# A Flamingo gated layer on one core: order of the weight loads and splits, queue of the first unit, place of the constants, and extra identity products in the prologue

**Profiler page.** How to read it: one execution, slowest core, us unless ns; L and a number is a source line. 1 busy time by engine, 2 the same in 40 slices (tenths; PEclk the granted TensorE clock), 3 DMA queues, 4 the chain that set the end, 5 groups by cost and what they waited for, 6 DMA issues and landing times.

```text
span 583.8 us, 17874 instructions
## 1 busy us (share of the span) xinstructions
PE 545.2 (93%) x5099; PEld 495.8 (85%) x5100; DVE 431.8 (74%) x1369; ACT 435.0 (75%) x1630; POOL 315.7 (54%) x604
## 2 busy tenths in 40 slices
PE   2898999999999999999999999999889999999991
PEld 1787999999999999999999999998777877788870
DVE  3587788887778888778888778877756657656676
ACT  1587888898888989888898888988745665555550
POOL 4505834556464564646456464553555755557762
PEclk9999999999999999999999999999999999999996
DMA  7330001010010100001010020000032323254486
GB/s 222 108 109 2 20 1 30 7 33 29 9 32 6 36 9 27 27 9 36 5 32 26 10 68 6 18 9 11 15 85 60 97 74 84 81 147 106 119 280 198
DMA packets 41197, 33.31 MB, mean 57 GB/s; under 512 B 5304, under 2 KB 37184, under 8 KB 41152
## 3 DMA queue, kind: packets, MB, share of 16 engines
q1 hardware_dynamic: 30864, 17.43, 11.4%
q0 software_dynamic: 4608, 9.51, 4.9%
q10 hardware_dynamic: 5680, 5.84, 3.3%
HBM read 19.03 MB, written 13.73 MB: 56 GB/s over the span
## 4 chain that ended last, share of the span: by engine, by line
PE 88%; ACT 4%; DVE 3%; issue 2%; DMA 2%; POOL 0%; POOLq 0%; SPq 0%; ACTq 0%; DVEq 0%
PE m L1047 10%; PE sa L1017 10%; PE m L1033 10%; PE m L993 9%; PE pj L924 9%; PE pj L926 7%; PE pj L925 7%; PE pj L1158 6%; ACT p_buf L737 2%; PE sa L924 2%; PE sb L924 2%; PE m L1133 2%; PE sb L926 2%; PE sb L925 2%; PE sa L926 2%
## 5 line engine op out<-in xcount | busy, mean ns | idle before, releaser
L737 ACT ACTIVATE p_buf<-sa,neg_maxa 128x128 f32<-128x128 f32 x256 | 92.4, 377 | 31.1 <-DVE neg_maxa L1411 31.1
L683 POOL DMA_INDIRECT results<-p_buf,places x80 | 77.8, 973 | 42.0 <-issue 21.6
L737 ACT ACTIVATE p_buf<-sb,neg_maxb 128x128 f32<-128x128 f32 x256 | 93.7, 381 | 0.0
L610 POOL DMA_INDIRECT sorted_rows<-rows,slot x64 | 66.1, 1033 | 34.0 <-issue 17.7
L747 ACT COPY pT_buf<-m 128x512 f32<-128x512 f32 x128 | 77.2, 604 | 2.5 <-PE m L1033 2.0
L660 POOL TENSOR_TENSOR p_buf<-p_buf,rdenb 128x512 f32<-128x512 f32 x31 | 40.4, 1304 | 70.9 <-DVE rdenb L1418 70.8
L1033 PE MATMUL m<-ident,p_buf 128*128 128x128 f32 x512 | 77.8, 275 | 0.8 <-ACT pT_buf L747 0.8
L1017 PE MATMUL sa<-qkT 64*128 64x128 f32 x512 | 66.8, 279 | 0.8 <-ACT p_buf L737 0.7
L1017 PE MATMUL sb<-qkT 64*128 64x128 f32 x512 | 66.9, 279 | 0.0
L1306 DVE COPY qkT<-pj 128x512 f32<-128x512 f32 x64 | 44.1, 689 | 30.7 <-PE pj L926 30.7
L993 PEld LDWEIGHTS m<-woT,oT 128*128 128x128 f32 x512 | 61.9, 191 | 4.2 <-ACT oT L751 1.9
(11 more groups left out here) (201 smaller groups left out, 1564.8 us busy)
## 6 DMA issues: line engine op xcount, KB each, us to landing
xt<-sorted_rows SPq DMA_DIRECT2D x64, 65.0 KB, 1.9
qkT<-results ACTq DMA_DIRECT2D x7, 512.0 KB, 5.2
x_in<-in_x SPq DMA_DIRECT2D x16, 128.0 KB, 2.2
c_in<-in_ctx SPq DMA_DIRECT2D x16, 128.0 KB, 2.3
out<-qkT ACTq DMA_DIRECT2D x8, 256.0 KB, 2.6
results<-p_buf,places POOLq DMA_INDIRECT x80, 2.5
sorted_rows<-pad_rows SPq DMA_DIRECT2D x2, 520.0 KB
sorted_rows<-pad_rows SPq DMA_DIRECT2D x16, 65.0 KB
```

Of the source, the lines that this page charges most:

```text
L610: nc.gpsimd.indirect_dma_start(sorted_rows[n], bass.IndirectOffsetOnAxis(slot[:, us, b, k:k + 1], axis=0), rows[:, us * UB + b, k, :], Non ...
L683: nc.gpsimd.indirect_dma_start(results, bass.IndirectOffsetOnAxis(places[:, r:r + 1], axis=0), y[:, r, :], None)\
L737: op = nc.scalar.activation(p_buf[:, c, place, i * P:(i + 1) * P], s_ps[o][c][:, i * P:(i + 1) * P], ACT.Exp, bias=neg_max[c][:, o, i:i + ...
```

**Starting point.**

| what | value |
|---|---|
| time, median of 3 runs | 584.02 us (584.0 to 586.38) |
| the profiled execution's own time | 585.68 us |
| span of the profile | 583.8 us |
| busy: TensorE matmul / weight load | 545.2 us (93%) / 495.8 us (85%) |
| busy: VectorE / ScalarE / GpSimd | 431.8 us (74%) / 435.0 us (75%) / 315.7 us (54%) |
| chain that ended last, by engine | TensorE 88%, ScalarE 4%, VectorE 3%, issue 2%, DMA 2% |

**Reference program.**

```python
x = x + tanh(g_xattn) * attention(layernorm(x), ctx, ctx)
#   qh = (query @ Wq.T) / 8, kh = (key @ Wk.T), vh = (value @ Wv.T), 16 heads of 64
#   out = softmax(qh kh^T) vh ; out @ Wo.T + bo
x = x + tanh(g_ffn) * ffn(layernorm(x))
#   logits = xt @ router_w.T ; the two largest give the experts and their shares
#   out += share_e * ((silu(xt @ w_gate[e]) * (xt @ w_up[e])) @ w_down[e])
```

**Patch.**

- SyncE's queue carries the half weights in the order Wq first half, Wk first half, Wq second half, Wk second half, then Wv, unit 1 and Wo. Unit 0 is loaded on ScalarE's queue, ahead of the small constants there.
- The splits follow the same order on TensorE, ScalarE and VectorE, with the QK parts 0 to 3 placed between them.
- GpSimd's constants wait until unit 0 is normalized.
- TensorE computes 6, 9 and 3 products of the identity with itself at three places; nothing reads their result.
- In the prologue of unit 1, two moves of QK parts on ScalarE go ahead of exponentials that they stood behind.

```diff
+WEIGHTS = [(0, 0), (1, 0), (0, 1), (1, 1), (2, 0), (2, 1)]
...
-        w_loaded = [sem(f"w{c}_loaded") for c in "qkvo"]
-        wq_half_loaded = sem("wq_half_loaded")
+        w_loaded = [sem(f"w{c}_loaded") for c in "vo"]
+        half_loaded = [[sem(f"w{c}_loaded{half}") for half in range(2)] for c in "qk"]
...
         @block.sync
-            by_chunk = Wq.rearrange("(c p) d -> p c d", p=P)
-            sp.dma_start(w_stage[0][:, 0:4, :], by_chunk[:, 0:4, :]).then_inc(wq_half_loaded, 16)
-            load(0, 0)
-            sp.dma_start(w_stage[0][:, 4:8, :], by_chunk[:, 4:8, :]).then_inc(w_loaded[0], 16)
-            sp.dma_start(w_stage[1], Wk.rearrange("(c p) d -> p c d", p=P)).then_inc(w_loaded[1], 16)
-            sp.dma_start(w_stage[3], Wo.rearrange("p (c d) -> p c d", d=P)).then_inc(w_loaded[3], 16)
-            sp.dma_start(w_stage[2], Wv.rearrange("(c p) d -> p c d", p=P)).then_inc(w_loaded[2], 16)
-            load(1, 1)
+            for w, half in WEIGHTS[:4]:
+                by_chunk = [Wq, Wk][w].rearrange("(c p) d -> p c d", p=P)
+                sp.dma_start(w_stage[w][:, 4 * half:4 * half + 4, :], by_chunk[:, 4 * half:4 * half + 4, :])\
+                  .then_inc(half_loaded[w][half], 16)
+            sp.dma_start(w_stage[2], Wv.rearrange("(c p) d -> p c d", p=P)).then_inc(w_loaded[0], 16)
+            load_unit(sp, 1, 1)
+            sp.dma_start(w_stage[3], Wo.rearrange("p (c d) -> p c d", d=P)).then_inc(w_loaded[1], 16)
...
         @block.gpsimd
             root_x(0)
+            pool.wait_ge(xn_ready, 1)
             nc.gpsimd.memset(ones[:, :], 1.0).then_inc(consts_ready, 1)
...
         @block.scalar
+            load_unit(act, 0, 0)
             act.dma_start(gates[:, 0:1], g_xattn.partition_broadcast(P)).then_inc(small_loaded, 16)
...
-            for half in range(2):
-                high_weights(0, half)
+            for w in range(2):
+                high_weights(w, 0)
             move("XT", 0, prologue_fill("XT", 0), 0)
-            for half in range(2):
-                high_weights(1, half)
+            move("QK", 0, prologue_fill("QK", 0), 0)
+            high_weights(0, 1)
             act.wait_ge(small_loaded, 64)
             nc.scalar.activation(tgates[:, :], gates[:, :], ACT.Tanh).then_inc(gates_ready, 1)
-            for k in range(0, 4, 2):
-                move("QK", k, prologue_fill("QK", k), 0)
+            high_weights(1, 1)
+            move("QK", 2, prologue_fill("QK", 2), 0)
...
+            move("QK", 0, prologue_fill("QK", 0, 1), 1)
             exps(1, 1, range(4), early=True)
-            move("QK", 0, prologue_fill("QK", 0, 1), 1)
+            move("QK", 2, prologue_fill("QK", 2, 1), 1)
             exps(1, 1, range(4, 8), early=True)
-            move("QK", 2, prologue_fill("QK", 2, 1), 1)
...
         @block.tensor
-            turn_weights(0)
+            def keep_busy(products):
+                for _ in range(products):
+                    nc.tensor.matmul(m_ps[1][:, 0:P], ident[:, :], ident[:, :], start=True, stop=True)
+
+            keep_busy(6)
+            turn_weights(0, [0])
+            keep_busy(9)
+            turn_weights(1, [0])
             fill("XT", 0, 0, prologue_fill("XT", 0), None)
-            turn_weights(1)
-            pe.wait_ge(w_moved, 4)
-            for k in range(4):
+            keep_busy(3)
+            pe.wait_ge(w_moved, 1)
+            fill("QK", 0, 0, prologue_fill("QK", 0), None)
+            turn_weights(0, [1])
+            pe.wait_ge(w_moved, 2)
+            fill("QK", 1, 0, prologue_fill("QK", 1), None)
+            turn_weights(1, [1])
+            for k in range(2, 4):
                 fill("QK", k, 0, prologue_fill("QK", k), None)
             turn_weights(2)
+            pe.wait_ge(w_moved, 3)
             scores(0, 0, 0, [prologue_fill("QK", k) for k in range(4)], early=True)
+            pe.wait_ge(w_moved, 4)
...
         @block.vector
             stats_x(0, 0, 16)
+            low_weights(0, 0)
             norm_x(0, 0)
-            for half in range(2):
-                low_weights(0, half)
+            low_weights(1, 0)
             move("XT", 0, prologue_fill("XT", 0), 0)
-            for half in range(2):
-                low_weights(1, half)
+            low_weights(0, 1)
+            move("QK", 1, prologue_fill("QK", 1), 0)
+            low_weights(1, 1)
+            move("QK", 3, prologue_fill("QK", 3), 0)
             stats_x(1, 1, 16)
             dve.wait_ge(small_loaded, 64)
             dve.wait_ge(gates_ready, 1)
             nc.vector.tensor_scalar(bo_t[:, :], bo_b[:, :], tgates[:, 0:1], None, ALU.mult).then_inc(bias_ready, 1)
-            for k in range(1, 4, 2):
-                move("QK", k, prologue_fill("QK", k), 0)
             for half in range(2):
                 low_weights(2, half)
             for c in range(2):
                 find_max(0, 0, c)
-            for k in range(5, 8, 2):
-                move("QK", k, prologue_fill("QK", k), 0)
+                move("QK", 5 + 2 * c, prologue_fill("QK", 5 + 2 * c), 0)
```

More of the change, by code:

```diff
@@ L396, in build, with load_unit @@
         ENDING, LAST = Body(NBODY - 2, ending=True), Body(NBODY - 1, last=True)
+        def load_unit(eng, u, par):
+            eng.dma_start(x_in[par][:, :, :], x[bass.ds(u * UB, UB)].rearrange("b t d -> t b d"))\
+               .then_inc(x_loaded[par], 16)
+            eng.dma_start(c_in[par][:, :, :], ctxt[bass.ds(u * UB, UB)].rearrange("b t d -> t b d"))\
+               .then_inc(c_loaded[par], 16)
         @block.sync
         def _(sp):
[L401 to L406, removed]
-            by_chunk = Wq.rearrange("(c p) d -> p c d", p=P)
-            sp.dma_start(w_stage[0][:, 0:4, :], by_chunk[:, 0:4, :]).then_inc(wq_half_loaded, 16)
-            load(0, 0)
-            sp.dma_start(w_stage[0][:, 4:8, :], by_chunk[:, 4:8, :]).then_inc(w_loaded[0], 16)
-            sp.dma_start(w_stage[1], Wk.rearrange("(c p) d -> p c d", p=P)).then_inc(w_loaded[1], 16)
-            sp.dma_start(w_stage[3], Wo.rearrange("p (c d) -> p c d", d=P)).then_inc(w_loaded[3], 16)
-            sp.dma_start(w_stage[2], Wv.rearrange("(c p) d -> p c d", p=P)).then_inc(w_loaded[2], 16)
-            load(1, 1)
+            for w, half in WEIGHTS[:4]:
[5 more added lines that the diff above has]
+            sp.dma_start(w_stage[3], Wo.rearrange("p (c d) -> p c d", d=P)).then_inc(w_loaded[1], 16)
             def load_expert(e):
@@ L425, in reload @@
                 sp.wait_ge(ctxT_taken, u - 1)
-                load(u, par)
+                load_unit(sp, u, par)
             for e in range(4):
@@ L704, in high_weights @@
             def high_weights(w, half):
-                act.wait_ge(w_full, 2 * w + half + 1)
+                act.wait_ge(w_full, WEIGHTS.index((w, half)) + 1)
                 nc.scalar.copy(w_hi[w][:, half * 512:half * 512 + 512], w_ps[w][half][:, :]).then_inc(w_hi_ready, 1)
@@ L911, in _, with turn_weights @@
             pe.wait_ge(ident_ready, 1)
-            def turn_weights(w):
-                for half in range(2):
-                    pe.wait_ge(wq_half_loaded if w == 0 and half == 0 else w_loaded[w], 16)
+            def turn_weights(w, halves=range(2)):
+                for half in halves:
+                    pe.wait_ge(half_loaded[w][half] if w < 2 else w_loaded[w - 2], 16)
                     for c in range(4):
@@ L1292, in low_weights @@
                 at = slice(half * 512, half * 512 + 512)
-                dve.wait_ge(w_hi_ready, 2 * w + half + 1)
+                dve.wait_ge(w_hi_ready, WEIGHTS.index((w, half)) + 1)
                 nc.vector.tensor_tensor(w_lo[w][:, at], w_ps[w][half][:, :], w_hi[w][:, at].bitcast(F32), ALU.subtract)\
```

**Estimate beforehand.** The prediction took the prologue to be bound by a chain from x's landing to the first scores, with TensorE busy nearly throughout behind it. 584.0 - 5.0 (first scores) + 0.7 (unit 1's norm) = 579.7 us, range 577.2 to 582.4.

**After the run.** Change in run time: -1.2%.

The changed kernel takes 578.14 us (median of 4 runs, 577.72 to 578.32), the kernel before 585.2 us in all its runs up to then (584.0 to 586.47). The ratio is 0.9881, with a 95% interval of 0.9861 to 0.99: faster by about 1.2%. The prediction had 579.7 us in a range of 577.2 to 582.4. The span of the profile fell from 583.8 to 576.3 us.

The account below looks back on a forecast made before the run.

Parts of the forecast that it names:

- That the chain from the landing of x decides: Prologue: a chain from the landing of x to the first scores binds; gains there mostly reach the end.
- The earlier landing: Start of the prologue: x, issued at once on a second queue, lands 1 to 2 us earlier than at 6.77 us.
- The norm without GpSimd's constants beside it: Norm of unit 0: constants moved behind it save 2.0 us; it ends near 9.6 instead of 13.12 us.
- The order of the halves against the clock: First QK product 5.2 us earlier; halves between products lose at most 1.9 us, about repaid by faster clock; scores gain 5.0.
- The price on unit 1: Norm of unit 1, beside GpSimd's splitting of the experts, may take over 2 instead of 0.59 us; 0.7 us counted lost.
- The way to the other side: Before the loop: waits for constants, splits and unit 2's loads give back all but 1 us; 583 or 585 us.
- The sum: Whole kernel: 584.0 less 5.0 at the first scores plus 0.7 for the norm of unit 1, giving 579.7 us.

**Why the prediction was right, and which terms were mis-sized.**

The kernel became faster by 1.2% (578.14 against 585.2 us) because the first scores start 6.84 us earlier, at 16.44 instead of 23.28 us, and TensorE, busy nearly throughout afterwards, passes the gain on. Three consecutive stretches make it up, in rows of the two traces: x lands 2.15 us earlier (4.62 against 6.77 us), its norm takes 1.98 us less (0.60 against 2.58 us), and the stretch from the turned unit 0 to the first scores is 2.71 us shorter (7.39 against 10.10 us). The sum is 6.84 us. The first comes from the second queue, the second from GpSimd's constants being out of the way, and the third from TensorE's faster clock, which the identity products bring forward.

**That the chain from the landing of x decides.** The prediction said that the kernel is bound there by a chain from x to the first scores. Right. With unit 0 put back on SyncE's queue x landed at 7.05 us, the kernel took 581.43 us, and the first scores came 4.62 us later, more than any other part cost. Of that, 2.43 us are the later turned unit 0.

**The earlier landing.** Estimated at 1 to 2 us, it was 2.15 us. The term was sized a little too small. Only 0.49 us of it is the earlier issue (at 0.78 us on ScalarE's queue, at 1.27 us on SyncE's before); from issue to landing x took 3.8 instead of 5.5 us, and 5.8 us when it was put back. The DMA rates show that early transfers as a whole ran faster. The first 10 us of the prologue in 40 slices of 0.25 us, for unit 0 on SyncE's queue and then for the changed kernel:

```profile
GB/s 0 0 0 0 0 0 0 4 6 19 62 150 201 162 211 158 78 0 33 82 90 92 158 267 314 346 340 340 328 320 295 287 291 289 293 291 293 289 291 283
```

```profile
GB/s 0 0 0 0 0 0 0 37 90 80 254 319 317 318 342 350 342 340 297 258 248 240 142 131 101 138 123 99 111 111 78 166 228 267 295 309 344 350 338 350
```

The changed kernel moves over 300 GB/s from 2.75 to 4.5 us; with one queue carrying all the large loads the rate stays at or below 211 GB/s until 5.75 us and drops to 0 at 4.25 us. The kernel before, also with one queue, stays at or below 203 GB/s until then. Why one queue starts so slowly was not tried. The Trainium skill, in "DMA: Bandwidth & Descriptors", section on queues, rings and completion order, says that each DMA engine takes turns between the queue rows that have work; this bears on x no longer standing behind a half weight, and the landing at 4.62 us agrees with it.

**The norm without GpSimd's constants beside it.** The prediction took 2.0 us; it was 1.98. The cause is shown and not only argued: with the constants alone moved back beside it, the norm took 2.25 us again, and the kernel 580.4 us. The Trainium skill, "SBUF — State Buffer", section on who interferes with whom, says that VectorE and GpSimd share a pair of SBUF ports, and that an instruction of VectorE that also uses this pair is blocked while GpSimd's instruction holds it. The trace agrees: beside a GpSimd fill of 1.83 us the norm lost 1.65 us in that kernel and 1.98 us in the kernel before.

**The order of the halves against the clock.** The prediction counted 5.2 us at the first product, because it needs one half weight instead of four, then took off 1.9 us for the halves between the products and gave most of them back by the faster clock, with moves on ScalarE and VectorE setting the pace. This is the step that was mis-sized, and its reason was wrong: it forecast the first scores at 18.3 us, a gain of 5.0 us, where they came at 16.44. The first product came 6.20 us earlier (11.20 against 17.40 us): 4.13 us of that are the earlier unit 0, and only 1.02 us the order. The order gave nothing in the end: with all halves split ahead of the products as before, the first product came 1.02 us later, the first scores 0.02 us later, and the kernel took 578.32 us. The clock gave the whole stretch behind unit 0: in the kernel before with identity products and nothing else, turned unit 0 to first scores took 7.40 us, not 10.10, with products of 0.28 instead of 0.41 us. Nor did the moves set the pace: from the first product to the first scores TensorE waited once, for 0.19 us.

What the order is worth at the slower clock is not shown. With the new order and no identity products the stretch is 8.89 us, 1.21 us less than in the kernel before. But there the faster clock also came sooner, 3.1 us behind the first product (14.6 us) where it had come 4.2 us behind it (21.6 us), and no run tells the two apart.

**The identity products need the other two parts.** Identity products do not make the clock fast for good. In the changed kernel, once the clock is fast, TensorE's waits are 0.46, 0.82 and 0.19 us, and the products stay at 0.28 us. Where the wait for unit 0 grew to 2.73 us (constants beside the norm) or 2.16 us (unit 0 on SyncE's queue), the first products took 0.41 us again, and another 0.92 and 2.19 us were lost. For the second of these the cause is shown: with that wait filled by 18 more products the QK products took 0.28 us and the stretch from the turned unit 0 to the first scores 7.32 us. (The kernel took 581.37 us all the same, as the filling ended 1.56 us too late.) That is why undoing the parts one at a time costs 1.32 us (identity products), 2.46 (constants), 4.62 (queue) and 0.02 us (order) at the first scores, 8.42 us in all, where the whole change gave 6.84.

**The price on unit 1.** The prediction counted 0.7 us lost because the norm of unit 1 meets GpSimd's splitting of the experts. It does: it took 1.79 instead of 0.59 us. But little of that reached the chain: the search for a maximum right behind it started 6.73 us earlier, and the first long wait of the loop ended 6.72 us earlier, against 6.84 at the first scores. This term was 0.1 us. The two moves on ScalarE that change places between these two points gave nothing that shows.

**The way to the other side** was that the loop waits for constants, splits and loads that did not move forward. It did not come: the last search for a maximum in the attention was still 6.94 us earlier.

**The sum.** It missed by 1.6 us (579.7 against 578.14), and errors in it partly cancel. The chain ahead of unit 0 gave 4.13 us where about 3.5 were counted, the stretch behind it 2.71 where about 1.5 were, and unit 1 took 0.1 instead of 0.7: 2.4 us too little in all. Against them stands the kernel before, which took 584.02 us in the runs that the sum started from and 585.2 us in all four.

**What to carry to other kernels.**

In a prologue, find what the first dense stage waits for, and give its load a queue of its own before arranging the rest by order of use; look for work on a neighbouring engine that merely happens to run beside a short step on that chain. Filling TensorE's waits pays when the clock would otherwise be slow at the first dense stage, but the filling has to end before the awaited data comes, and the waits left behind it have to stay short. Undo the parts one by one before crediting one: here the order of the weight halves, which took most of the diff, was worth 0.02 us at the first scores.

**What the runs showed of the hardware that was not expected.**

- An identity product of 128 x 128 in float32 stands in the trace as two matmuls (18 of them as x36 in 4.18 us, 0.23 us for each product at the faster clock), a transpose of the same size as one (four in 0.60 us). I had sized the fillers by the transpose and made both added fillings about 1.5 us too long.
- The granted clock reads 1.00 in the kernel before also while its products take 0.41 us; in these prologues it shows less than 1.00 only where the clock had been fast once and fell (0.76 and 0.79 with unit 0 on SyncE's queue, 0.76 with the constants beside the norm). In a prologue the duration of like products is the surer sign.
- With two queues carrying large loads from the start, the rate was 254 to 350 GB/s between 2.5 and 5 us; with one it was 0 to 211 GB/s in the same time, and 25 to 203 GB/s in the kernel before.
